# Softmax column sums: the last two steps of a group summed by TensorE instead of VectorE

**Profile.** How to read it: one execution, slowest core, us unless ns; L and a number is a source line. 1 busy time by engine, 2 the same in 40 slices (tenths; PEclk the granted TensorE clock), 3 DMA queues, 4 the chain that set the end, 5 groups by cost and what they waited for, 6 DMA issues and landing times.

```text
span 2092.6 us, 39837 instructions; the slowest of 8 cores (2085.9 to 2092.6 us)
## 1 busy us (share of the span) xinstructions
PE 2011.2 (96%) x12096; PEld 622.5 (30%) x12096; DVE 1685.1 (81%) x1890; ACT 1986.0 (95%) x2137; POOL 34.1 (2%) x67
## 2 busy tenths in 40 slices
PE   4889989999999999999999999999999999999997
PEld 3532222233332222333222222223333222222221
DVE  5968999998787777778777777877777788788897
ACT  5978999999999999999999999999999999999995
POOL 0001001000000000000000000000000000000000
PEclk9999999999999999999999999999999999999998
DMA  8433003200002112000121111211002212355566
GB/s 223 134 76 52 1 13 60 54 1 1 1 5 70 54 49 57 6 1 19 56 61 52 41 61 51 56 47 41 6 2 41 69 64 82 107 158 180 182 211 212
DMA packets 70572, 138.99 MB, mean 66 GB/s; under 512 B 8288, under 2 KB 9312, under 8 KB 70240
## 3 DMA queue, kind: packets, MB, share of 16 engines
q1 hardware_dynamic: 60048, 119.04, 18.1%
q0 software_dynamic: 9744, 17.31, 5.3%
q10 hardware_dynamic: 576, 0.09, 0.0%
HBM read 103.38 MB, written 50.33 MB: 73 GB/s over the span
## 4 chain that ended last, share of the span: by engine, by line
PE 87%; DVE 4%; issue 3%; ACT 2%; DMA 2%; DVEq 0%; SPq 0%; ACTq 0%; POOL 0%; POOLq 0%
PE pS L489 29%; PE pO L506 24%; PE pF L439 6%; PE pF L471 6%; PE pF L423 6%; PE pF L416 6%; PE pF L430 6%; ACT pbuf L610 2%; DVE psum_p L755 2%; DMA slots<-x 1%; PE pF L451 1%; PE pF L518 1%; PE pF L443 1%; PE pF L521 1%; PE pF L461 1%
## 5 line engine op out<-in xcount | busy, mean ns | idle before, releaser
L610 ACT ACTIVATE pbuf<-pS 128x1024 f16<-128x1024 f32 x2048 | 1927.4, 1027 | 53.8 <-PE pS L491 48.7
L755 DVE TENSOR_TENSOR psum_p<-psum_p,pbuf 128x2048 f16<-128x2048 f16 x896 | 1094.8, 1222 | 108.0 <-ACT pbuf L610 68.8
L489 PE MATMUL pS<-qbuf,kbuf 64*128 64x512 f16 x1920 | 742.0, 387 | 14.8 <-ACT pbuf L610 14.7
L491 PE MATMUL pS<-qbuf,kbuf 64*128 64x512 f16 x1920 | 742.9, 387 | 0.0
L506 PE MATMUL pO<-pbuf,slots 128*64 128x512 f16 x2048 | 634.4, 391 | 5.5 <-ACT pbuf L610 5.3
L508 PE MATMUL pO<-pbuf,slots 128*64 128x512 f16 x2048 | 634.7, 391 | 0.0
L489 PEld LDWEIGHTS pS<-qbuf,kbuf 64*128 64x128 f16 x1920 | 177.3, 92 | 770.6 <-issue 769.5
L506 PEld LDWEIGHTS pO<-pbuf,slots 128*64 128x64 f16 x2048 | 140.8, 108 | 236.8 <-issue 236.4
L678 DVE TENSOR_TENSOR xh<-pF,xh 128x512 f32<-128x512 f32 x192 | 131.2, 688 | 82.8 <-PE pF L443 43.5
L491 PEld LDWEIGHTS pS<-qbuf,kbuf 64*128 64x128 f16 x1920 | 177.3, 92 | 0.0
L471 PE MATMUL pF<-xnt,slots 128*128 128x512 f16 x512 | 148.7, 388 | 7.5 <-DVE xh L678 5.2
(11 more groups left out here) (65 smaller groups left out, 919.6 us busy)
## 6 DMA issues: line engine op xcount, KB each, us to landing
part_scr<-xh SPq DMA_DIRECT2D x128, 256.0 KB, 2.1
xh<-part_scr SPq DMA_DIRECT2D x128, 256.0 KB, 3.2
slots<-x SPq DMA_DIRECT2D x32, 512.0 KB, 4.2
xh<-x SPq DMA_DIRECT2D x64, 256.0 KB, 3.0
out<-xh SPq DMA_DIRECT2D x64, 256.0 KB, 3.8
wkb<-wk POOLq DMA_DIRECT2D x8, 256.0 KB, 6.0
wqb<-wq POOLq DMA_DIRECT2D x8, 256.0 KB, 7.0
wvb<-wv POOLq DMA_DIRECT2D x4, 512.0 KB, 5.7
```

Of the source, the lines that this page charges most:

```text
L489: te.matmul(b[:, 0:512], k[0:64, kc * 128:(kc + 1) * 128], q[0:64, :], start=True, stop=True)
L491: te.matmul(b[:, 512:1024], k[64:128, kc * 128:(kc + 1) * 128], q[64:128, :], start=True, stop=True, tile_position=(64, 0)).then_inc(s_sc, 1)
L610: sc.activation(pbuf(s)[:, (u % 2) * 1024:(u % 2 + 1) * 1024], ps[u % 2], AF.Exp, bias=-LN64, scale=0.125).then_inc(s_ex, 1)
L755: v.tensor_tensor(psb(g), psb(g), pbuf(s), ALU.add).then_inc(s_add, 1)
```

**Timings so far.**

| what | before |
|---|---|
| time, median of 3 (lowest) | 2095.07 us (2093.27) |
| profiled execution: its time, and span of its slowest core | 2094.14 us, 2092.6 us |
| TensorE matmul busy | 2011.2 us, 96% |
| ScalarE busy | 1986.0 us, 95% |
| VectorE busy | 1685.1 us, 81% |
| granted TensorE clock, mean of a core | 0.994 to 0.997 |
| chain of work that ended last | PE 87%, DVE 4%, issue 3%, ACT 2%, DMA 2% |

**Reference program.**

```python
x = L0_attn_hidden_states                  # (8, 4096, 1024)
xn = _layernorm(x, axis=-1)
x = x + _L0_attn_ref(xn, Wq, bq, Wk, bk, Wv, bv, Wo, bo) + _L0_ffn_ref(xn, w_freq_real, w_freq_imag, bias)
...
scores = jnp.einsum('bhqd,bhkd->bhqk', q, k) * scale
attn = jax.nn.softmax(scores, axis=-1)
out = jnp.einsum('bhqk,bhkd->bhqd', attn, v)
...
x_freq = jnp.fft.fft(x, axis=-1)
y = jnp.real(jnp.fft.ifft(jnp.einsum('bnd,do->bno', x_freq, w), axis=-1))
```

**Modification.** Steps 0 to 13 of a group still go into VectorE's running sum; steps 14 and 15 are no longer added there. `sums` multiplies the ones matrix with the running sum and with these two `pbuf`s, 12 matmuls of 512 columns instead of 4, in one PSUM accumulation. It waits for 13 additions of the group and for all its exponentials. ScalarE overwrites the two `pbuf`s once the group's sums are made.

```diff
+ADDED = 14
@@ adds_at
-            return g * (NST - 1) + max(d, 1)
+            return g * (ADDED - 1) + min(max(d, 1), ADDED - 1)
@@ sums
-                b, e = pf[plan.bank[j]], psb(g)
-                te.wait_ge(s_con2, plan.con_ord[plan.before[j]] + 1)
-                te.wait_ge(s_add, adds_at(NST * g + NST - 1))
-                te.matmul(b[0:64, :], ONE, e[:, 0:512], start=True, stop=False, skip_group_check=True)
-                te.matmul(b[64:128, :], ONE, e[:, 512:1024], start=True, stop=False,
-                          tile_position=(0, 64), skip_group_check=True)
-                te.matmul(b[0:64, :], ONE, e[:, 1024:1536], start=False, stop=True,
-                          skip_group_check=True)
-                te.matmul(b[64:128, :], ONE, e[:, 1536:2048], start=False, stop=True,
-                          tile_position=(0, 64), skip_group_check=True).then_inc(s_z, 1)
+                b = pf[plan.bank[j]]
+                wait_consumed(te, plan.before[j])
+                te.wait_ge(s_add, (ADDED - 1) * (g + 1))
+                te.wait_ge(s_ex, 2 * NST * (g + 1))
+                parts = [psb(g)] + [pbuf(NST * g + d) for d in range(ADDED, NST)]
+                last = 2 * len(parts) - 1
+                for n in range(2 * len(parts)):
+                    e = parts[n // 2][:, (n % 2) * 1024:(n % 2 + 1) * 1024]
+                    te.matmul(b[0:64, :], ONE, e[:, 0:512], start=(n == 0), stop=(n == last),
+                              skip_group_check=True)
+                    mm = te.matmul(b[64:128, :], ONE, e[:, 512:1024], start=(n == 0),
+                                   stop=(n == last), tile_position=(0, 64), skip_group_check=True)
+                mm.then_inc(s_z, 1)
@@ exps
-                    sc.wait_ge(s_add, adds_at(s - NP))
+                    if (s - NP) % NST < ADDED:
+                        sc.wait_ge(s_add, adds_at(s - NP))
+                    else:
+                        sc.wait_ge(s_z, (s - NP) // NST + 1)
@@ add
-                elif d > 1:
+                elif 1 < d < ADDED:
```

**Outcome.** Run time went up by 2.2%.

The change makes the kernel slower: the ratio of its time to the time before is 1.0215, with a 95% interval of 1.0185 to 1.0244, which leaves open whether it is more than 2%. Two of its four runs (2305.42 and 2328.60 us) and one of the four before (2310.28 us) had one die at a lower granted clock and are left out; the others took 2139.09 and 2138.79 us, against 2093.27 to 2095.07 us before.

What follows compares the result with a forecast made beforehand. The prediction took TensorE to set the pace from about 400 us on, with VectorE the fuller engine between 130 and 400 us. Its terms, 47 - 6 - 5 = +36 us, gave 2131 us, slower by 1.7%, range 2110 to 2148 us.

Steps and rivals of the forecast that it cites:

- the likelier of its brackets: Whole kernel: time within 2% of before, chance 0.65, against 0.32 for slower and 0.03 for faster by over 2%.
- the largest term: From 400 us to the last sums: eight added matmuls cost about 0.86 us a group, 55 groups, +47 us.
- the two terms that were to give time back: Between 130 and 400 us, VectorE's relief: -6 us; waits for the last addition and the kernel's end: -5 us.
- VectorE's additions lie beside the path: Between 700 and 1900 us: the removed additions, 156 us of VectorE time, are nearly worthless because VectorE has 257 us to spare.
- The beginning: Between 130 and 400 us: VectorE's relief wins back about half of a 14 us loss and hides added matmuls, -6 us.
- Waits before the sums and the end: At the sums: no wait for the last addition, 3.3 us in all; last group's end about 2 us more; -5 us.
- The way to no slowdown: VectorE-bound stretch gains its full 14 us; ScalarE's pace sets most steps, added matmuls fall mostly into slack; about 2095 us.

**Why the prediction was right, and where a term was off.**

The prediction was 2131 us, slower by 1.7%; the time was 2139 us, slower by 2.15% (1.85 to 2.44%), so that the likelier of its brackets, within 2%, is not confirmed. Direction, mechanism and the largest term held; the two terms that were to give time back, 11 us together, gave about 3 us on the slowest cores and next to nothing on the median core: these are the 8 us that were missing.

- **Main cause: the eight added matmuls of a group run as four pairs on a TensorE that is busy 1196.12 of 1200 us in the steady stretch, 0.86 us a group.** Forecast: 55 groups x 0.86 = +47 us. From the 9th to the 64th group the changed kernel lost 46.4 us, its steady period being 31.45 instead of 30.59 us. With the change kept and only these matmuls taken out, the period was 30.58 us and the time 2085.73 us. With only these matmuls added to the kernel before, it was 31.43 us and 2145.48 us.
- **VectorE's additions lie beside the path.** Held: 156 us less work on VectorE is worth 8.4 us in all, 2094.14 - 2085.73 us, measured with the change kept and its added matmuls taken out.
- **The beginning, forecast -6 us: this step failed.** It said that between 130 and 400 us VectorE is the fuller engine, that its relief wins back half of a loss of 14 us, and that the relief hides the added matmuls there. Its reading of the rows was wrong: of 140 us between 260 and 400 VectorE is busy 128.65, TensorE 128.66 and ScalarE 131.86, and between 130 and 260 us VectorE is the least busy of the three. The 14 us were also read on a core whose granted clock was 0.96 between 130 and 260 us; on cores 1, 2 and 4, at 1.00, the same two windows hold 132 to 133 and 143 of ScalarE's instructions instead of 127 and 142, a loss of 7 to 8 us by the same working (these cores are also some 5 us further on in their work).

  The slowest cores show a gain of 6.98 us from the 1st to the 9th group without the added matmuls and of 3.04 us with them, but the clock is in both numbers. The quickest of the eight cores, at 0.99 to 1.00 in that stretch, take 252.58 us before, 245.86 us with the change and without its added matmuls, and 252.78 us with the change (medians: 253.80, 248.47 and 253.39 us). The two transposes on such a core, first without the added matmuls (core 1), then with the whole change (core 3):

```profile
132.51 0.71 DVE L741 STREAM_TRANSPOSE rt<-pF 128x512 f32<-128x512 f32 x1
...
378.36 0.72 DVE L741 STREAM_TRANSPOSE rt<-pF 128x512 f32<-128x512 f32 x1 [1.87 <-PE pF L526]
```
```profile
133.84 0.71 DVE L741 STREAM_TRANSPOSE rt<-pF 128x512 f32<-128x512 f32 x1
...
386.62 0.72 DVE L741 STREAM_TRANSPOSE rt<-pF 128x512 f32<-128x512 f32 x1 [2.79 <-PE pF L526]
```

  So the relief won 6.7 us where half of 14 was forecast; that the size fits is partly luck, since it is nearly the whole of a loss half as large. And nothing was hidden: the added matmuls took 6.9 us back, 8 x 0.86, and between these two cores each of the eight groups paid 0.82 to 0.92 us. Even with VectorE unrelieved, in the kernel before with only the matmuls added, 257.83 us against 252.58, the stretch hid only about 1.6 us of them. The relief came as shorter waits: TensorE's waits for VectorE between 120 and 400 us fell from 11.0 to 3.7 us, while its waits for ScalarE's exponentials before the scores stayed at 8.7 us. The shares of the chain by line, in 130 to 400 us on the slowest cores, before and after:

```profile
by line: PE pS L489 17.5%; issue 14.6%; PE pO L506 14.2%; DVE psum_p L755 13.7%; ACT pbuf L610 9.6%; PE pF L416 5.9%; PE pF L451 5.9%; PE pF L423 5.7%; DMA wvb<-wi 3.2%; DVE slots L674 1.5%; PE pF L461 1.3%; DVE xh L695 1.3%; PE pF L518 0.9
```
```profile
by line: PE pS L490 25.6%; PE pO L507 21.6%; PE pF L452 10.2%; ACT pbuf L617 9.2%; PE pF L417 7.2%; PE pF L424 6.7%; issue 6.3%; PE pF L524 3.8%; DMA wvb<-wi 3.0%; DVE psum_p L762 2.6%; PE pF L462 2.2%; DVE slots L681 1.0%; DVE rt L741 0.5%
```

  VectorE's additions fell from 13.7% to 2.6% of it, and time with no wait to be seen (issue) from 14.6% to 6.3%; TensorE's lines took their place, the sums 3.8% among them. Once VectorE is relieved, TensorE sets most of the pace there too, and what was added to it shows in full. The forecast used the same slack twice.
- **Waits before the sums and the end, forecast -5 us.** The step said that the sums, freed of the last addition, save 3.3 us of TensorE's waits, and the last group about 2 us more. This term hardly exists. Without the matmuls the relief from the 9th to the 64th group is 1.36 us; behind the last group's sums nothing was gained, 2137.5 - 2117.85 = 19.7 us to the end against 2092.6 - 2074.01 = 18.6 us before. Of the 3.3 us that TensorE had waited for the last addition ahead of the sums, 1.2 us lie before 400 us, where the term for the beginning had counted them already, and the forecast for the end itself did not come true.
- **The way to no slowdown, ScalarE's pace setting most steps, fell.** Work of the same amount spread over four steps of a group, where a TensorE that waits for ScalarE would have swallowed it, gave a period of 31.41 us and 2143.01 us.

The sum as measured, in the span of the slowest cores: +0.5 us up to the first group's sums, -3.0 us in the groups to the 9th, +46.4 us to the 64th, +1.1 us at the end: +45.0 us of rounded terms, 2137.5 - 2092.6 = 44.9 us. By the medians of the eight cores the second term is only -0.4 us, and the span grows by about 47 us, from 2088.1 to 2135.5 us.

The Trainium skill, "Trainium Kernel Development and Optimization", section "Performance Expectations", calls matmul busy time a bad metric for how close a kernel is to roofline, because matmuls are pipelined. No run here measures the distance to a roofline; what this case shows is that the busy share did not tell the cost: 96% before and after, while the period grew by 0.86 us. The spacing in the chain and the absence of waits before the matmuls told the cost, 0.86 us forecast and measured.

**What to carry to other kernels.**

Before work is moved from one engine to another, look at which of the two ever waits in the steady stretch: here the engine that hardly ever waited paid every added slot in full (0.86 us a group), and the one with a fifth of its time free gave nothing back. Price a matmul by the distance to the next one in the chain, among neighbours of its own tile shape, not by its duration. Slack that a relieved engine leaves can be counted once: as time won, or as a place to hide the new work. Before a loss is put down to an engine, look at the granted clock of the rows it is read from, and at a second core.

**What the runs showed that was not expected.**

ScalarE's busy share hides waiting. The change and the kernel with the same work spread over the steps have nearly the same period, 31.45 and 31.41 us. In the window of 700 to 1900 us the change does 1221 instructions on ScalarE in 1147.14 busy us; the window of the spread kernel (length; busy of PE, PEld, DVE, ACT and POOL with instructions; clock; DMA share; GB/s) is this:

```profile
700.00:1900.00 1200.00, 1197.38 (x7219) 360.97 (x7217) 912.29 (x930) 1170.24 (x1223) 6.22 (x11) 1.00 0.16 47
```

So ScalarE is busy 0.940 us an instruction in the one and 0.957 us (1170.24 / 1223) in the other, with the mean of one exponential at 1027 and 1025 ns. Successive exponentials overlap in the records, and the delay goes there: summed over the records of this window, the overlaps are 104.3 us in the change and 81.2 us in the spread kernel, the gaps between them 52.6 and 29.8 us. A small delay of many exponentials shortens their overlap and still counts as busy; only a longer one leaves a gap and counts as waiting. The kernel before showed ScalarE 98% busy in this stretch, 1179.94 of 1200 us, and it did not set the pace: work added to TensorE alone came through with 0.82 to 0.86 us of its 0.86 us a group.
